# Integer feed-forward, gate phase: the rounding of x moves from VectorE to GpSimd

## What was changed

The two steps of the rounding are issued by GpSimd, for all 16 tiles in order. They wait for the scale, and from tile 2 on the second step waits for the transpose that frees its buffer. The all-reduce of the sums comes behind tile 6 of that order. VectorE's two steps a tile are gone.

```diff
--- before.py
+++ after.py
@@ -2409,6 +2409,7 @@
     SIG = 65536.0
     RING = 4
     WARM = 14
+    BITS_BEHIND = 6
     CUTS = ((0, 512), (512, FF))
     with ExitStack() as ctx:
         st = Stage(nc, ctx, "ig")
@@ -2647,15 +2648,6 @@
             nc.vector.reciprocal(scal[:, 1:2], scal[:, 0:1]).then_inc(xsteps, 1)
             dve.wait_ge(xsteps, 2)
 
-            def quant(t):
-                nc.vector.tensor_scalar(xr[:, t % 2, :], core.xn[:, t, :], scal[:, 1:2], MAGIC, ALU.mult, ALU.add
-                                        ).then_inc(scaled, 1)
-                if t >= 2:
-                    dve.wait_ge(x_ps, t - 1)
-                dve.wait_ge(scaled, t + 1)
-                nc.vector.tensor_scalar(xi[:, t % 2, :], xr[:, t % 2, :], MAGIC, QMAX, ALU.subtract, ALU.min
-                                        ).then_inc(x_ready, 1)
-
             def gate_max(t):
                 dve.wait_ge(gate_mm, t + 1)
                 nc.vector.tensor_reduce(gate_top[:, t:t + 1], ps[t % 2][:, 0:FF], AX.X, ALU.max,
@@ -2700,11 +2692,7 @@
                     nc.vector.tensor_scalar(nat[:, w, :], nat[:, w, :], -1.0, MAGIC, ALU.max, ALU.add
                                             ).then_inc(clipped, 1)
 
-            quant(0)
-            quant(1)
             for t in range(TILES):
-                if t + 2 < TILES:
-                    quant(t + 2)
                 gate_max(t)
                 if t in (1, 2, 3):
                     bit_sum(t - 1)
@@ -2781,10 +2769,23 @@
 
         @block.gpsimd
         def _(pool):
+            def quant(t):
+                nc.gpsimd.tensor_scalar(xr[:, t % 2, :], core.xn[:, t, :], scal[:, 1:2], MAGIC, ALU.mult, ALU.add
+                                        ).then_inc(scaled, 1)
+                if t >= 2:
+                    pool.wait_ge(x_ps, t - 1)
+                pool.wait_ge(scaled, t + 1)
+                nc.gpsimd.tensor_scalar(xi[:, t % 2, :], xr[:, t % 2, :], MAGIC, QMAX, ALU.subtract, ALU.min
+                                        ).then_inc(x_ready, 1)
+
             nc.gpsimd.tensor_copy(ident16[:, :], core.ident[:, :]).then_inc(ident_ready, 1)
-            pool.wait_ge(summed, 3)
-            nc.gpsimd.partition_all_reduce(total[:, :], part[:, :], P, bass.bass_isa.ReduceOp.add
-                                           ).then_inc(reduced, 1)
+            pool.wait_ge(xsteps, 2)
+            for t in range(TILES):
+                quant(t)
+                if t == BITS_BEHIND:
+                    pool.wait_ge(summed, 3)
+                    nc.gpsimd.partition_all_reduce(total[:, :], part[:, :], P, bass.bass_isa.ReduceOp.add
+                                                   ).then_inc(reduced, 1)
             for step, (lo, hi) in ((1, (0, 1)), (8, (1, 3)), (13, (3, 4))):
                 pool.wait_ge(ends.sem, step)
                 nc.gpsimd.partition_all_reduce(reach[:, lo:hi], most[:, lo:hi], P, bass.bass_isa.ReduceOp.max
```

## The computation

```python
def act_qdq(x):
    qmax = 2.0 ** (ACT_BITS - 1) - 1.0            # ACT_BITS = 16
    scale = jnp.maximum(jnp.max(jnp.abs(x)) / qmax, 1e-12)
    return jnp.clip(jnp.round(x / scale), -qmax - 1.0, qmax) * scale
...
x = act_qdq(x)
up = act_qdq(x @ lpbq_dequant(w_up).T)
gate = act_qdq(x @ lpbq_dequant(w_gate).T)
sig = fixed_qdq_u16(jax.nn.sigmoid(gate))
gate = act_qdq(gate * sig)
o = act_qdq(gate * up)
return o @ lpbq_dequant(w_down).T
```

## The kernel as it stood

| what | value |
|---|---|
| time, median of 3 runs | 1981.89 us (1979.24 to 1986.81) |
| the profiled execution: time, span | 1981.4 us, 1979.7 us |
| mean granted TensorE clock | 0.967 |
| PE, DVE, ACT, POOL busy over the span | 93%, 64%, 41%, 14% |
| gate phase (1377.6 to 1428.5 us): PE busy | 46.06 of 50.90 us |
| gate phase: DVE, ACT, POOL busy | 36.87, 22.76, 0.43 us |
| gate phase: granted clock in its first 6.6 us, then | 0.63, then 1.00 |

### Its profile

How to read it: one execution, slowest core, us unless ns; L and a number is a source line. 1 busy time by engine, 2 the same in 40 slices (tenths; PEclk the granted TensorE clock), 3 DMA queues, 4 the chain that set the end, 5 groups by cost and what they waited for, 6 DMA issues and landing times. The chain is left out here.

```text
span 1979.7 us, 39008 instructions
## 1 busy us (share of the span) xinstructions
PE 1831.8 (93%) x13655; PEld 1503.6 (76%) x13656; DVE 1271.3 (64%) x4643; ACT 820.2 (41%) x2233; POOL 279.4 (14%) x514
## 2 busy tenths in 40 slices
PE   8899998999998999999999998997982989999987
PEld 6567765777777998999999997775542877778854
DVE  7868776888884451122122154676797539999988
ACT  3433334666663111111111102874587434445578
POOL 2001112000001340000000064331000320001022
PEclk9999998999998999999999998998996989999999
DMA  6211112121113712332322121111000031111100
GB/s 235 91 56 43 48 49 86 44 86 44 44 44 103 255 49 83 90 89 86 90 87 87 27 63 55 47 47 65 2 0 0 7 102 36 37 39 40 25 14 31
DMA packets 142595, 124.98 MB, mean 63 GB/s; under 512 B 76896, under 2 KB 121704, under 8 KB 140648
## 3 DMA queue, kind: packets, MB, share of 16 engines
q1 hardware_dynamic: 131576, 107.65, 17.1%
q0 software_dynamic: 3072, 8.39, 1.3%
q10 hardware_dynamic: 7792, 6.95, 1.0%
HBM read 86.39 MB, written 36.63 MB: 62 GB/s over the span
## 5 line engine op out<-in xcount | busy, mean ns | idle before, releaser
L1797 ACT ACTIVATE me_sg<-me_ps_g 128x512 f32<-128x512 f32 x106 | 63.3, 597 | 484.1 <-PE me_ps_g L1662 484.1
L1837 DVE TENSOR_TENSOR me_h<-me_sg,me_ps_u 128x512 f32<-128x512 f32 x106 | 72.9, 687 | 272.6 <-PE me_ps_u L1662 272.6
L1293 ACT ACTIVATE ca_e<-ca_scored,ca_neg_max 128x256 f32<-128x256 f32 x256 | 126.5, 495 | 71.6 <-DVE ca_neg_max L1367 71.6
L1662 PE MATMUL me_ps_g<-me_x_turned,me_w 128*128 128x128 f32 x1184 | 144.7, 275 | 2.6 <-DVE me_x_turned L1857 2.6
L1662 PEld LDWEIGHTS me_ps_g<-me_x_turned,me_w 128*128 128x128 f32 x1184 | 140.6, 192 | 5.9 <-issue 4.3
L1662 PE MATMUL me_ps_u<-me_x_turned,me_w 128*128 128x128 f32 x1184 | 144.3, 275 | 0.0
L1662 PEld LDWEIGHTS me_ps_u<-me_x_turned,me_w 128*128 128x128 f32 x1184 | 138.2, 192 | 0.0
L1670 PE MATMUL me_ps_y<-me_w,me_h 128*128 128x256 f32 x592 | 133.9, 379 | 0.0
L3034 ACT ACTIVATE sc_y_all<-ss_v 128x16 f32<-128x16 f32 x256 | 60.9, 238 | 142.5 <-DVE ss_v L3131 100.5
L1670 PEld LDWEIGHTS me_ps_y<-me_w,me_h 128*128 128x128 f32 x592 | 109.6, 190 | 13.4
L1367 DVE CUSTOM_DVE_ANT_0 ca_scored<-ca_main,ca_mask_add 128x256 f32<-128x256 f32 x256 | 90.8, 421 | 28.6 <-PE ca_main L1236 28.6
(11 more groups left out here) (464 smaller groups left out, 4335.5 us busy)
## 6 DMA issues: line engine op xcount, KB each, us to landing
me_w<-in_L_ffn_w_e SPq DMA_DIRECT2D x24, 1024.0 KB, 8.1
ca_k_list<-kv_out SPq DMA_DIRECT2D x28, 256.0 KB, 2.3
ca_v_list<-kv_out SPq DMA_DIRECT2D x28, 256.0 KB, 2.3
sk_gb<-scan_g_band SPq DMA_DIRECT2D x14, 512.0 KB, 3.7
moe_x_list<-me_zeros SPq DMA_DIRECT2D x1, 5248.0 KB, 20.5
me_x_tile<-moe_x_list SPq DMA_DIRECT2D x152, 32.0 KB, 2.1
moe_y_list<-me_y ACTq DMA_DIRECT2D x37, 128.0 KB, 1.7
ca_kT<-ca_k_list SPq DMA_DIRECT2D x4, 1024.0 KB, 5.1
```

What stands on the lines that cost most here:

```text
L1293: nc.scalar.activation(e[:, g % 4, e_, it, :], scored[:, g % 2, e_, it, :], ACT.Exp, scale=-1.0, bias=neg_max[:, g % 2, n:n + 1], accum_ou ...
L1662: last = nc.tensor.matmul(ps[:, j * P:(j + 1) * P], w[:, n, kt, f:f + P], x[:, kt, :], start=(kt == 0), stop=(kt == KD - 1))
L1797: nc.scalar.activation(sg[:, c, :], ps_g[c][:, :], ACT.Silu).then_inc(done, 1)
L1837: nc.vector.tensor_tensor(h[:, c, :, :].rearrange("p j n -> p (j n)"), sg[:, c, :], ps_u[c][:, :], ALU.mult).then_inc(done[c], 1)
```

## Expected

TensorE was taken to set the gate phase's pace, 2.80 us a tile, except where VectorE's queue delays the rounding. Terms -4.6 + 0.8 + 0.3 = -3.5 us gave 1978.5 us, between 1974 and 1985.5.

## Measured

Run time stayed within half a per cent, up by 0.41%.

| what | before | after |
|---|---|---|
| time, median | 1982.74 us (1978.85 to 1986.81, 12 runs) | 1990.37 us (1988.49 to 1996.58, 12 runs) |
| ratio after / before | | 1.0041, 95% interval 1.0031 to 1.0051 |
| span of the profiled execution | 1979.7 us | 1986.9 us |
| gate phase | 54.21 us | 62.90 us |

What follows compares the result with a forecast made beforehand.

Steps and rivals of the forecast that it cites:

- What the change takes off VectorE's queue: Gate phase: 0.35 + 0.30 us a tile leaves VectorE, winning about 4.6 us that sums and clips cost TensorE.
- The rounding hides under 2.80 us: Gate phase, once running: GpSimd's two rounding steps take an estimated 1.3 us a tile, hidden under TensorE's 2.80 us.
- The start costs 0.8 us: Start of gate phase: two tiles must be rounded before the first product, which comes about 0.8 us later.
- Tile 7 waits 0.3 us behind the all-reduce: Gate phase, GpSimd: rounding of tile 7 waits behind the all-reduce of the sums, about 0.3 us.
- The way to slower that was named: Gate phase: GpSimd's step takes twice the estimate or stalls beside clips; at 3.1 us a tile, about 1988 us.

## Afterwards

### Why the prediction was wrong

The main cause of the loss is a gap of 6.8 us on GpSimd between its all-reduce of the weight sums and its next ordinary step, the rounding of tile 7. With the gap of 6.1 us ahead of the all-reduce it held TensorE up for 8.55 us, and the low clock after that stall took another 2.07 us. The gap ahead of the all-reduce has only 0.8 us of the 8.55, as the third sum, for which the all-reduce waits, ended at 1395.54 us in any case. With that one all-reduce replaced by a small TensorE product and the rounding left on GpSimd, the gate phase (from the scale to the all-reduce of the gate maxima) took 52.19 us in place of 62.90, and the kernel went from 1.0041 of the time before to 0.9989 (0.9977 to 1.0000).

Point by point, the forecast was 1978.5 us, 3.5 us less than before; 1990.37 us was measured.

- **What the change takes off VectorE's queue.** The forecast said that sums and clips cost TensorE about 4.6 us and that all of it would be won, as two PSUM halves absorb what is left. Right. The stretch from product 1 to product 5 won 3.21 us and the one beside the clips 1.32 us, 4.53 together.
- **The rounding hides under 2.80 us, TensorE's time for a tile, once running.** Right. It took 1.54 us a tile where nothing collided (0.48 and 1.06), a little over the estimate of 1.3. Beside VectorE's clips the second step took 2.06 to 2.14 us, together 2.5 to 2.6 us, and 3.5 us in the first of these tiles, where the first step was slowed too (1.33 us); no product came late. The way to slower that was named, GpSimd as the pace, did not happen, though the time it gave (1988 us) is near the one measured; that is luck. Its sum was also wrong by its own terms: with the rounding off VectorE's queue the 4.6 us are won even at 3.1 us a tile, so 1981.9 - 4.6 + 4.8 + 2 gives 1984 us.
- **The start costs 0.8 us.** Too small. Two tiles of about 1.55 us ahead of the first product delayed it by 1.50 us, and the first product's own stretch, which the forecast put at nothing, grew from 3.89 to 4.99 us. With the sum on TensorE and the first two tiles rounded by VectorE again, the phase became 2.16 us shorter than with the sum on TensorE alone. The longer first product is the clock's: in the 7.4 us ahead of it the granted clock was 0.50, the lower level, and 0.55 in its first 5.0 us, where before it was 0.71 in the first 3.8 us; both are about 2.7 us of full clock. From the second product on it was 1.00, up to the stall.
- **Tile 7 waits 0.3 us behind the all-reduce.** This is the step that failed. The forecast named no source for the 0.3 us; the all-reduce's own record is 0.43 us long. It put at nothing what GpSimd needs to go from rounding to an all-reduce and back. The rows of the kernel before do not show that time, because every all-reduce in this layer was followed by another one or by a long wait for VectorE. Measured, this step cost 10.6 us (8.55 + 2.07).

That the gap belongs to the change of kind, and not to the all-reduce, was shown in the old kernel with probes that nobody waits for: a second all-reduce started at once, the first ordinary step 6.93 us later, and the kernel's time was unchanged (ratio 0.9993). In every kernel of this document a pair of records named MODIFY_POOL_CONFIG stands at each change between an all-reduce and an ordinary step, so also in each of these gaps: the all-reduce started 6.0 us after the pair ahead of it, and the rounding of tile 7 started 6.8 us after the next pair. That the time goes into an exchange of GpSimd's code is inferred: the trace holds no DMA packet in either gap, and nothing else that would show it. The Trainium skill, "GPSIMD Engine Reference", section 2.1 (Instruction dispatch), says that the first call of a freshly loaded GpSimd kernel also pays a code load of about 6 us, counted from such a record, with no instruction in the profile. The trace agrees for the step ahead of the all-reduce (6.0 us); behind an all-reduce it was longer, 6.83 and 6.93 us.

Why could nothing hide it? GpSimd can be at most two tiles ahead, as it rounds into two buffers, and TensorE frees one every 2.80 us. Between the end of tile 6's rounding (1390.40) and the start of tile 7's (1403.76) lie 13.4 us: 6.1 of gap, 0.4 of all-reduce, 6.8 of gap. More buffers were not tried, nor another place for the all-reduce in GpSimd's order.

Settled, then: the all-reduce between two tiles cost about 10.6 us, with both gaps and the low clock behind the stall, the start about 2.6, and the gain of 4.5 was real. Their sum, 8.7 us, is the phase's growth and, within its interval, the kernel's.

### What to carry to other kernels

Before work is moved to GpSimd, list what else GpSimd does in that stretch, in order. Here each change between an all-reduce and an ordinary step took 6 to 7 us that no row of the old profile showed, and it must fall where the engine has that time to spare. A three-column sum over partitions can go to TensorE at 0.17 us, which takes the exchange away. A step that stands ahead of a pipeline's first product is paid in full: leave its first tiles with the faster engine, and move the rest.

### What the runs showed of the hardware

- The gap shows as "issue" behind an all-reduce, but ahead of one it hides under the name of the last semaphore: the row names VectorE's sum, which had ended 0.96 us earlier. The delay between a releaser's end and the start (0.14 us before the change, where the change of kind lay 21.8 us back) gives it away. The pairs of MODIFY_POOL_CONFIG in the packed trace mark both places.
- Two steps of the same shape differed by a factor of two on GpSimd: 0.48 us (times a column, plus a constant) and 1.06 us (minus a constant, min a constant). The cause is open.
- A step of GpSimd beside VectorE's clip from SBUF grew from 1.06 to 2.06 us or more, while the clip kept its 1.28 or 1.22 us, except for the first, which took 1.47. Here GpSimd's step had started 0.54 us earlier than the clip:

```profile
1416.83 2.06 POOL L2778 TENSOR_SCALAR ig_xi<-ig_xr 128x256 f32<-128x256 f32 x1 [0.16 <-PE ig_ps_x L2474]
1417.37 1.28 DVE L2689 TENSOR_SCALAR if_up<-if_up,ig_inv 128x2048 f32<-128x2048 f32 x1
```

The sums, reductions from SBUF, did not slow it: its first step took 0.48 us at 1387.69, in the middle of the sum that ran from 1387.14 to 1389.42. The other way round, GpSimd's probes stretched VectorE's own rounding steps in the old kernel from 0.35 to 0.45 and 0.47 us.
